# The state update of a linear attention block: twelve products of four heads against 32 products of one head

### Which function is being tuned?

```python
def _L0_attn_ref(x, qkv_w, qkv_b, out_w, out_b):      # 16 heads of 32
    qkv = (x @ qkv_w.T + qkv_b).reshape(b, l, 3, NUM_HEADS, HEAD_DIM)
    ...
    q = jax.nn.relu(q) + FEATURE_EPS
    k = jax.nn.relu(k) + FEATURE_EPS
    kv = jnp.cumsum(jnp.einsum('bhld,bhle->bhlde', k, v), axis=2)
    k_cum = jnp.cumsum(k, axis=2)
    num = jnp.einsum('bhld,bhlde->bhle', q, kv)
    den = jnp.maximum(jnp.einsum('bhld,bhld->bhl', q, k_cum)[..., None], DEN_EPS)
    ...
    return (num / den) @ out_w.T + out_b
# x: 8 x 1024 x 512 float32
x = x + _L0_attn_ref(_layernorm(x), ...)
x = x + _L0_ffn_ref(_layernorm(x), ...)               # int8 matrix product of 512 x 512
```

### What was edited?

An update is one call of 32 products. The weights of each are the keys of one head (128 by 32), and its result goes to the 32 output partitions of that head alone. The high keys are multiplied by high and low values in one product of 66 columns, whose two halves land side by side; the low keys by the high values in one of 33 columns, added to the second half. So the accumulator holds two terms per group of heads, 4 x 2 x 33 columns, all four groups in one call. VectorE adds it to `state` in one instruction of 264 columns. GpSimd adds the two terms (132 columns) and then applies the mask to the sum, read four times by a broadcast. The second call of each pair is gone from the orders of TensorE and VectorE, and the counts waited for are changed to match.

```diff
-            state = buf(one, "state", [P, HG, 4, VW])
+            state = buf(one, "state", [P, HG, 2, VW])
+            s_sum = buf(one, "s_sum", [P, HG, VW])
...
-                    pool.wait_ge(s_added, 2 * updates(c) + 2)
+                    pool.wait_ge(s_added, updates(c) + 1)
                     if updates(c) > 0:
                         pool.wait_ge(s_lo_done, updates(c))
-                    pool.tensor_tensor(s_own[:, :, :, :], state[:, :, :, :], own_head[:, :, :, :], ALU.mult).then_inc(s_masked, 1)
+                    pool.tensor_tensor(s_sum[:, :, :], state[:, :, 0, :], state[:, :, 1, :], ALU.add).then_inc(s_summed, 1)
+                    pool.wait_ge(s_summed, updates(c) + 1)
+                    pool.tensor_tensor(s_own[:, :, :, :], s_sum[:, :, :].unsqueeze(2).to_broadcast([P, HG, 4, VW]), own_head[:, :, :, :], ALU.mult).then_inc(s_masked, 1)
...
-                def keys_values(c, half):
+                def keys_values(c):
...
-                    terms = ((0, v_hi), (0, v_lo), (1, v_hi))
-                    for i in range(2):
-                        g = 2 * half + i
-                        for n, (kp, vp) in enumerate(terms):
-                            mm = pe.matmul(st[:, i * 4 * VW:(i + 1) * 4 * VW].rearrange("p (h w) -> p h w", w=VW), kn[:, kp, g, :],
-                                           vp[:, par, c % GROUP, 4 * g:4 * g + 4, :],
-                                           start=(i == 0 and n == 0), stop=(i == 1 and n == len(terms) - 1), skip_group_check=True)
+                    for g in range(HG):
+                        for a in range(4):
+                            pe.matmul(st[a * D:(a + 1) * D, 2 * g * VW:2 * (g + 1) * VW].rearrange("p (s w) -> p s w", w=VW),
+                                      kn[:, 0, g, a * D:(a + 1) * D], v_halves[:, par, c % GROUP, 4 * g + a, :, :],
+                                      start=(g == 0), stop=False, skip_group_check=True)
+                        for a in range(4):
+                            mm = pe.matmul(st[a * D:(a + 1) * D, (2 * g + 1) * VW:2 * (g + 1) * VW], kn[:, 1, g, a * D:(a + 1) * D],
+                                           v_hi[:, par, c % GROUP, 4 * g + a, :], start=False, stop=(g == HG - 1), skip_group_check=True)
                     mm.then_inc(st_ready, 1)
...
-                def add_to_state(c, half):
+                def add_to_state(c):
...
-                    own = state[:, 2 * half:2 * half + 2, :, :].rearrange("p g h w -> p (g h w)")
-                    new = st[:, 0:8 * VW]
+                    own = state[:, :, :, :].rearrange("p g s w -> p (g s w)")
+                    new = st[:, 0:2 * HG * VW]
```

In the repeated part of TensorE's order, two chunks a turn (VectorE's order loses its second calls in the same way):

```diff
                     scores(n - 1, 2)
-                    keys_values(n - 2, 1)
                     transpose_x(n + 3)
...
-                    keys_values(n - 1, 0)
+                    keys_values(n - 1)
...
                     scores(n, 2)
-                    keys_values(n - 1, 1)
                     project_qk(g + 1, 4)
...
-                    keys_values(n, 0)
+                    keys_values(n)
```

More of the change, by code:

```diff
@@ L190, in build @@
         s_masked = sem("s_masked")
+        s_summed = sem("s_summed")
         own_head_ready = sem("own_head_ready")
@@ L861, in keys_values @@
                     par, _at = place(c)
[L862 to L869, removed]
-                    terms = ((0, v_hi), (0, v_lo), (1, v_hi))
-                    for i in range(2):
-                        g = 2 * half + i
-                        for n, (kp, vp) in enumerate(terms):
-                            mm = pe.matmul(st[:, i * 4 * VW:(i + 1) * 4 * VW].rearrange("p (h w) -> p h w", w=VW), kn[:, kp, g, :],
-                                           vp[:, par, c % GROUP, 4 * g:4 * g + 4, :],
-                                           start=(i == 0 and n == 0), stop=(i == 1 and n == len(terms) - 1), skip_group_check=True)
+                    pe.wait_ge(kn_done, updates(c) + 1)
+                    pe.wait_ge(v_lo_done, upto(c))
+                    if updates(c) > 0:
+                        pe.wait_ge(s_added, updates(c))
+                    for g in range(HG):
[6 more added lines that the diff above has]
+                                           v_hi[:, par, c % GROUP, 4 * g + a, :], start=False, stop=(g == HG - 1), skip_group_check=True)
                     mm.then_inc(st_ready, 1)
@@ L944, in _ @@
                 scores(1, 1)
-                keys_values(0, 0)
+                keys_values(0)
                 project_v(1, 0)
@@ L950, in _ @@
                 outputs(0, 1)
-                keys_values(0, 1)
                 scores(1, 2)
@@ L956, in _ @@
                 project_qk(2, 1)
-                keys_values(1, 0)
+                keys_values(1)
                 project_qk(2, 2)
@@ L964, in _ @@
                 outputs(1, 1)
-                keys_values(1, 1)
                 project_qk(2, 4)
@@ L973, in _ @@
                 scores(3, 0)
-                keys_values(2, 0)
+                keys_values(2)
                 project_qk(2, 7)
@@ L981, in _ @@
                 transpose_attn(1)
-                keys_values(2, 1)
                 transpose_x(7)
@@ L992, in _ @@
                 transpose_attn(2)
-                keys_values(3, 0)
+                keys_values(3)
                 scores(4, 0)
@@ L1002, in _ @@
                 scores(4, 3)
-                keys_values(3, 1)
                 project_qk(3, 5)
@@ L1009, in _ @@
                 project_qk(3, 7)
-                keys_values(4, 0)
+                keys_values(4)
                 transpose_x(8)
@@ L1051, in _ @@
                     scores(n + 1, 1)
-                keys_values(N - 6, 1)
                 transpose_attn(N - 7)
@@ L1067, in _ @@
                 outputs(N - 5, 0)
-                keys_values(N - 5, 0)
+                keys_values(N - 5)
                 scores(N - 4, 2)
@@ L1078, in _ @@
                 transpose_keys(N - 4)
-                keys_values(N - 5, 1)
                 project_qk(N // GROUP - 1, 7)
                 scores(N - 3, 1)
-                keys_values(N - 4, 0)
+                keys_values(N - 4)
                 project_out(N - 6)
@@ L1087, in _ @@
                 scores(N - 3, 3)
-                keys_values(N - 4, 1)
                 project_v(N // GROUP - 1, 1)
@@ L1094, in _ @@
                 scores(N - 2, 0)
-                keys_values(N - 3, 0)
+                keys_values(N - 3)
                 scores(N - 2, 1)
@@ L1098, in _ @@
                 transpose_keys(N - 2)
-                keys_values(N - 3, 1)
                 outputs(N - 3, 0)
@@ L1102, in _ @@
                 outputs(N - 3, 1)
-                keys_values(N - 2, 0)
+                keys_values(N - 2)
                 scores(N - 2, 3)
                 scores(N - 1, 0)
-                keys_values(N - 2, 1)
                 project_out(N - 4)
@@ L1187, in split_values @@
                         act.wait_ge(o_ready, upto(c - AHEAD, 2))
-                        act.wait_ge(st_ready, 2 * updates(c - AHEAD + 1))
+                        act.wait_ge(st_ready, updates(c - AHEAD + 1))
                     act.wait_ge(v_done, upto(c))
@@ L1206, in copy_keys @@
                     if updates(c) > 0:
-                        act.wait_ge(st_ready, 2 * updates(c))
+                        act.wait_ge(st_ready, updates(c))
                     act.wait_ge(kt_ready, updates(c) + 1)
@@ L1717, in normalise @@
                                       rden[:, :, :].unsqueeze(3).to_broadcast([P, 2, HB, D]), ALU.mult).then_inc(attn_ready, 1)
-                def add_to_state(c, half):
+                def add_to_state(c):
                     if not updates_state(c):
                         return
-                    dve.wait_ge(st_ready, 2 * updates(c) + half + 1)
+                    dve.wait_ge(st_ready, updates(c) + 1)
                     if updates(c) > 0:
                         dve.wait_ge(s_masked, updates(c))
-                    own = state[:, 2 * half:2 * half + 2, :, :].rearrange("p g h w -> p (g h w)")
-                    new = st[:, 0:8 * VW]
+                    own = state[:, :, :, :].rearrange("p g s w -> p (g s w)")
+                    new = st[:, 0:2 * HG * VW]
                     if c % CB == 0:
@@ L1899, in _ @@
                 finish_values(1, 0)
-                add_to_state(0, 0)
+                add_to_state(0)
                 ln_inverse(3)
@@ L1903, in _ @@
                 split_x(5)
-                add_to_state(0, 1)
                 low_out()
@@ L1909, in _ @@
                 split_scores(2, 0)
-                add_to_state(1, 0)
-                add_to_state(1, 1)
+                add_to_state(1)
                 split_attn(0)
@@ L1919, in _ @@
                 split_x(6)
-                add_to_state(2, 0)
+                add_to_state(2)
                 residual(0)
@@ L1926, in _ @@
                 split_x(7)
-                add_to_state(2, 1)
                 normalise(2)
@@ L1932, in _ @@
```

(30 more changed lines are left out.)

### Where does the old version spend its time?

One profiled execution on the slowest core, in us unless ns is written; L12 is line 12 of the kernel. 1 busy time (PEld: TensorE's weight loads), 2 busy tenths in 40 slices (PEclk: granted clock), 3 DMA queues, 4 the chain that ended last, 5 costly groups with the idle time before them and its releaser, 6 DMA issues.

```text
span 1073.3 us, 29299 instructions
## 1 busy us (share of the span) xinstructions
PE 1047.6 (98%) x10735; PEld 779.6 (73%) x10735; DVE 806.8 (75%) x1603; ACT 727.8 (68%) x1319; POOL 866.1 (81%) x1094
## 2 busy tenths in 40 slices
PE   5999999999999999999999999999999999998998
PEld 3777777778778777777787877877777777764554
DVE  5867777778787778777777777777777777698776
ACT  6776666676676666666766766666667667654997
POOL 2579887878788888888788887888788888893998
PEclk9999999999999999999999999999999999999999
DMA  7323343333333333333333333333333333233995
GB/s 274 80 50 93 97 109 94 86 81 91 92 90 90 86 92 97 100 88 88 91 87 87 88 92 90 87 100 99 90 87 81 90 91 93 51 117 103 383 403 211
DMA packets 74976, 120.69 MB, mean 112 GB/s; under 512 B 16465, under 2 KB 16977, under 8 KB 74834
## 3 DMA queue, kind: packets, MB, share of 16 engines
q1 hardware_dynamic: 74304, 118.29, 37.6%
q10 hardware_dynamic: 530, 0.54, 0.2%
HBM read 36.97 MB, written 31.46 MB: 64 GB/s over the span
## 4 chain that ended last, share of the span: by engine, by line
PE 93%; DVE 3%; ACT 1%; issue 1%; DMA 1%; POOL 1%; SPq 0%; DVEq 0%; ACTq 0%; POOLq 0%
PE unit L737 30%; PE unit L750 15%; PE misc L818 14%; PE acc L2188 5%; PE sc L786 5%; PE o_st L874 4%; PE o_st L840 3%; PE o_st L849 3%; PE unit L720 3%; PE misc L804 2%; PE unit L770 2%; PE o_st L854 2%; PE tp L2178 1%; PE acc L2193 1%; DMA stack<-qkv_wt 1%
## 5 line engine op out<-in xcount | busy, mean ns | idle before, releaser
L737 PE MATMUL unit<-xt_hi,w_hi 128*128 128x256 f16 x1000 | 273.0, 273 | 2.4 <-ACT relu L1159 2.2
L737 PE MATMUL unit<-xt_hi,w_lo 128*128 128x256 f16 x1000 | 272.9, 273 | 0.0
L737 PE MATMUL unit<-xt_lo,w_hi 128*128 128x256 f16 x1000 | 272.9, 273 | 0.0
L1159 ACT ACTIVATE relu<-unit,qk_bias_scaled 128x256 f32<-128x256 f32 x250 | 117.5, 471 | 152.1 <-PE unit L737 151.6
L1612 DVE SCALAR_TENSOR_TENSOR x_ring<-sc,x_ring 128x512 f16<-128x512 f32 x256 | 174.3, 684 | 46.8 <-ACT x_ring L1201 44.0
L506 POOL TENSOR_TENSOR qk_lo<-f_t,qk_hi 128x512 f16<-128x512 f32 x128 | 148.4, 1160 | 56.1 <-ACT qk_hi L1178 56.1
L1201 ACT ACTIVATE x_ring<-sc 128x512 f16<-128x512 f32 x256 | 148.0, 591 | 59.0 <-PE sc L786 59.0
L523 POOL TENSOR_SCALAR_AFFINE_SELECT x_ring<-x_ring 128x512 f16<-128x512 f16 x256 | 164.3, 642 | 26.4 <-DVE x_ring L1612 26.1
L525 POOL TENSOR_SCALAR_AFFINE_SELECT x_ring<-x_ring 128x512 f16<-128x512 f16 x256 | 168.0, 656 | 0.0
L737 PEld LDWEIGHTS unit<-xt_hi,w_hi 128*128 128x128 f16 x1000 | 97.8, 98 | 20.7 <-ACT relu L1159 3.0
L737 PEld LDWEIGHTS unit<-xt_lo,w_hi 128*128 128x128 f16 x1000 | 97.9, 98 | 16.4
(11 more groups left out here) (224 smaller groups left out, 2711.0 us busy)
## 6 DMA issues: line engine op xcount, KB each, us to landing
stack<-qk_hi SPq DMA_DIRECT2D x504, 64.0 KB, 2.0
xs<-x SPq DMA_DIRECT2D x64, 256.0 KB, 2.7
stack<-qk_lo SPq DMA_DIRECT2D x256, 64.0 KB, 2.0
out<-res SPq DMA_DIRECT2D x64, 256.0 KB, 5.3
x_spill<-xs SPq DMA_DIRECT2D x56, 256.0 KB, 2.3
x_ring<-x_spill SPq DMA_DIRECT2D x56, 256.0 KB, 5.6
stack<-qkv_wt SPq DMA_DIRECT2D x6, 512.0 KB, 8.2
x_ring<-out_wt SPq DMA_DIRECT2D x1, 1024.0 KB, 12.1
```

What stands on the lines that cost most here:

```text
L737: mm = pe.matmul(dst[:, 0:GT], wp[:, k, f:f + P], xp[:, g % 2, k, :], start=(n == 0), stop=(n == len(terms) - 1))
L1159: act.activation(relu[:, i % 4, :], src[:, 0:GT], ACT.Relu, bias=qk_bias_scaled[:, f:f + 1]).then_inc(qk_done, 1)
```

### What were the times without the change?

| what | value |
|---|---|
| time, median of 3 runs | 1075.56 us (1075.49 to 1076.29) |
| time of the profiled execution | 1075.05 us |
| its span in the trace | 1073.3 us |
| TensorE (PE) busy | 1047.6 us, 98% |
| VectorE (DVE) busy | 806.8 us, 75% |
| ScalarE (ACT) busy | 727.8 us, 68% |
| GpSimd (POOL) busy | 866.1 us, 81% |
| granted TensorE clock, mean | 0.998 of 2.4 GHz |
| share of PE in the chain that ended last | 93% |

### What happened to the run time?

The kernel now needs 1.2% less time.

The changed kernel takes 1062.64 us (1061.71 to 1065.27, 3 runs) against 1075.56 us: a ratio of 0.9883 with a 95% interval of 0.9855 to 0.9911, 12.9 us less. Timed again later it took 1063.14 us (1062.64 to 1063.72) against 1075.83 us, a ratio of 0.9881 (0.9864 to 0.9897). The profiled execution took 1062.64 us, with a span of 1060.8 us.

A forecast was written before the change was run, and what follows sets the result against it. TensorE was taken as the bound: 0.18 us saved in each of 56 updates, 10 us in all, gave 1065.5 us; GpSimd might give back 1 or 2 us. Forecast 1066 us, 8 times in 10 between 1052 and 1087.

The forecast's parts named there:

- TensorE sets the time: Whole kernel: TensorE, busy for 98% of the span, bounds it, so the time of the state products counts.
- the columns streamed are the same: State update on TensorE: 32 small products stream the same 1,584 columns as the twelve products before.
- The overlap, put halfway between none and full: State products on TensorE: between 6 ns (complete overlap) and 28 ns (none), 17 ns each; 0.54 us an update, 10 us saved.
- the work saved on VectorE: State update on VectorE: two additions of 0.43 us become one, said not to lie on the path.
- The strongest way to the other side: State products: floor stays per product, an update costs 0.91 us, 0.19 us more, kernel 1086 us; slower had chance 0.32.
- The floor: Small products on TensorE: a least time whatever the columns; 57 ns a pair of 66 and 33, 25 ns for 33 alone.
- the sum on GpSimd: State update on GpSimd: adding the two terms costs some 0.4 us and does not lie on the path.
- a fuller GpSimd: GpSimd, with the new sum added to its work: may give back 1 or 2 us of the saving.

### Why was the prediction right, and where it missed?

The change made the kernel 12.9 us faster (1075.56 to 1062.64 us) because products whose results go to different quarters of the output partitions run at the same time in TensorE. Four such products start 0 to 5 ns apart, and a round of four costs 26 to 29 ns, about what one small product costs alone. The 32 small products of an update take 0.22 us where the 12 large ones took 0.61 us. With the same 32 products ordered so that the eight of one quarter follow each other, the block takes 0.60 us and the kernel 1081.9 us, slower than before the change. With two quarters in turn it is 0.35 us and 1069.9 us. In the steady part, 48 chunks with 42 updates, the kernel before takes 12.0 us longer than the changed one, and the steps between TensorE's products account for 12.6 us.

- **That TensorE sets the time, and that the columns streamed are the same: right.** Before, TensorE was busy 98% of the span, and 1,584 columns an update stayed 1,584. With the products ordered quarter after quarter, which left them only part of the overlap, the kernel was 6 us slower than before the change: without overlap there was nothing to gain.
- **The overlap, put halfway between none and full, 17 ns a product: right in kind, too careful in size.** It is 6.8 ns a product (219 ns for 32), nearly a quarter of the 28 ns average step of a small product. The Trainium skill, page "TensorE: Matmul & The Clock Gate", Part 3, states this overlap of column tiles, with about 4 ns for each further one; the trace agrees with 0 to 5 ns between their starts. On the size of the gain the order decided, which the prediction did not discuss: products of different quarters must be neighbours in the program.
- **The borders between whole-array and quarter products: left out of the sum.** Going from whole-array products to quarter products costs about 90 ns (a transposition ahead of them holds its place for 203 ns instead of 109), and coming back 110 ns where a whole-array product has 60, with 10 more on the next step. An update costs 0.43 us in all, not the predicted 0.54 us, nor the 0.22 us of its products. The prediction put the products 0.32 us too dear and the borders, 0.21 us, at nothing: the two errors partly cancelled. Over 56 updates TensorE saved 16.7 us, not 10. With the new products in two calls instead of one the kernel took 1075.2 us, level with the kernel before (ratio 0.9990, 0.9980 to 0.9999): merging the calls is worth 12.0 to 12.5 us, nearly the whole gain, and the trace gives that time to TensorE's borders (0.22 us more an update), not to the work saved on VectorE.
- **The strongest way to the other side, that each small product keeps its own floor and the kernel takes 1086 us: did not happen.** The floor is there: a round costs 29 ns with 66 columns and still 26 or 27 ns with 33. But four quarters share one.
- **That the sum on GpSimd costs 0.4 us an update and does not lie on the path: the duration was right (0.42 us), the path was wrong.** Without the sum (the mask applied to one term, the low terms left out) the kernel took 1058.6 us, 4.5 us less than the changed kernel timed again. With an addition of the same shape behind the mask, whose result nobody reads, it took 1060.0 us. So 3.1 us are the later masked state; the remaining 1.4 us, GpSimd's time, is not clear of the spread. The prediction foresaw 1 or 2 us for a fuller GpSimd and nothing for the later state. It is lost at the ends of the attention stage: from chunk 9 to chunk 57 (of 64, counted from 0) the kernels with and without the sum take the same 697.1 us, but the last six chunks take 57.8 or 59.2 us (two executions) instead of 56.5 us, and chunk 9 comes 1.7 to 2.1 us later.

The forecast of 1066 us thus came close in part by luck, by two misses against each other: it put 6.7 us too little for the saving on TensorE, and 2.5 us or more too little for the sum on GpSimd (4.5 us against at most 2).

### What carries over to other kernels?

Where the weights of a product hold several heads and only the blocks of a head with itself are wanted, products of one head each cost no more columns, and four of them run at once, round after round, if neighbours in the program write to different quarters of the output partitions; read the starts in the timeline to see whether they do. Gather them into long blocks, since the two changes between whole-array and quarter products around a block of 16 cost twice as much as its products (0.21 us against 0.11 us). An operation added to a chain between engines can be free in the steady part and still cost at the two ends, where here the chain that ended last went through GpSimd: compare the progress of the stages, not the averages.

### What did the runs show that was not expected?

- A round of four quarter products costs 29 ns with 66 columns and 26 or 27 ns with 33. Halving the columns saved 2 or 3 ns, so at this size a product of 33 columns costs nearly as much as one of 66.
- With the products ordered quarter by quarter, products still overlap in the middle of the block, some with starts 6 ns apart (485.154 and 485.160 us in one trace), where neighbours in the program share a quarter. There the program has products of 66 and 33 columns strictly in turn, but two of 66 start in a row and then two of 33: the recorded starts are not in program order. A block of 32 takes 0.60 us, 19 ns a product and not 28. It looks as if the first product of the next quarter is taken in 6 ns behind the fifth of this one, ahead of three that wait; how far ahead TensorE looks was not tried.
- The change between whole-array and quarter products takes about 0.2 us a block (88 ns in on average, 110 ns out and 10 ns behind it, where 0, 60 and 0 are usual), and one more pair of changes an update made the kernel 12 us slower. Whether it is a drain of the array or the start of the other weight load was not separated.
